# A decoder layer on one core: finer waits for the score banks, a reordered normalization, paced scatters, and fewer idle matrix products

**Profiler page.** How to read it: one execution, slowest core, us unless ns; L and a number is a source line. 1 busy time by engine, 2 the same in 40 slices (tenths; PEclk the granted TensorE clock), 3 DMA queues, 4 the chain that set the end, 5 groups by cost and what they waited for, 6 DMA issues and landing times.

```text
span 593.8 us, 22154 instructions
## 1 busy us (share of the span) xinstructions
PE 531.5 (90%) x7747; PEld 399.3 (67%) x7748; DVE 386.3 (65%) x1275; ACT 335.7 (57%) x870; POOL 347.1 (58%) x475
## 2 busy tenths in 40 slices
PE   5878999999999999998999999969999899999980
PEld 3545565565765665666666767759989799999630
DVE  5758787786777688668686576655665544445095
ACT  2436476665765675676666666636545455555143
POOL 5747487743534864854658356856766544444374
PEclk9969999999999999999999999979999999999995
DMA  5231432142574340340312130021223322222393
GB/s 155 91 108 36 140 100 82 39 153 52 150 212 151 97 125 20 89 136 31 99 38 63 49 105 25 30 51 51 76 76 96 78 65 60 55 57 59 98 254 89
DMA packets 68785, 52.58 MB, mean 89 GB/s; under 512 B 8752, under 2 KB 65077, under 8 KB 68690
## 3 DMA queue, kind: packets, MB, share of 16 engines
q1 hardware_dynamic: 62994, 41.92, 25.9%
q0 software_dynamic: 4352, 8.53, 4.5%
q10 hardware_dynamic: 1344, 0.85, 0.5%
HBM read 33.10 MB, written 18.64 MB: 87 GB/s over the span
## 4 chain that ended last, share of the span: by engine, by line
PE 56%; DVE 20%; issue 9%; POOL 5%; DMA 5%; ACT 3%; SPq 1%; POOLq 0%; ACTq 0%; DVEq 0%
DVE nmp L1307 8%; PE S L1057 8%; PE AV L864 6%; PE ST L830 5%; PE SM L1083 4%; PE AV L1083 4%; PE W L912 4%; PE SM L889 3%; PE ST L836 3%; PE AV L969 2%; DVE onorm L1318 2%; DMA expert_out<-va,ks 2%; PE SM L877 1%; DMA ks<-routed 1%; PE W L934 1%
## 5 line engine op out<-in xcount | busy, mean ns | idle before, releaser
L1128 ACT ACTIVATE prob<-ST 128x512 f32<-128x512 f32 (+1 forms) x256 | 138.2, 591 | 67.1 <-PE ST L836 66.4
L1307 DVE TENSOR_REDUCE nmp<-S 128x4 bf16<-128x308 f32 (+1 forms) x251 | 139.1, 575 | 52.0 <-PE S L796 51.0
L1257 ACT ACTIVATE va<-S,b1s 128x128 f32<-128x128 f32 x284 | 81.0, 368 | 70.5 <-PE S L1057 69.9
L1919 POOL DMA_INDIRECT expert_out<-va,ks x71 | 69.9, 985 | 62.6 <-DVE va L1633 52.8
L830 PE MATMUL ST<-nmt,onesr 32*77 32x128 bf16 (+1 forms) x1024 | 73.9, 219 | 15.8 <-DVE nmp L1307 13.9
L830 PEld LDWEIGHTS ST<-nmt,onesr 32*77 32x77 bf16 (+1 forms) x1024 | 53.5, 102 | 48.8 <-issue 41.8
L864 PE MATMUL AV<-prob,va 77*32 77x128 f32 (+1 forms) x2048 | 83.3, 281 | 0.0
L1057 PE MATMUL S<-va 128*128 128x128 f32 x568 | 77.3, 280 | 2.6 <-DVE va L1620 1.2
L1849 POOL DMA_INDIRECT routed<-pay,dest x64 | 66.5, 1039 | 17.4 <-issue 16.3
L1057 PEld LDWEIGHTS S<-va 128*128 128x128 f32 x568 | 70.4, 195 | 3.8 <-issue 2.8
L864 PEld LDWEIGHTS AV<-prob,va 77*32 77x32 f32 (+1 forms) x2048 | 48.5, 110 | 22.4 <-ACT prob L1128 14.3
(11 more groups left out here) (278 smaller groups left out, 1167.0 us busy)
## 6 DMA issues: line engine op xcount, KB each, us to landing
ks<-routed SPq DMA_DIRECT2D x72, 65.0 KB, 1.9
q2s<-q_parts SPq DMA_DIRECT2D x32, 128.0 KB
qs<-q_parts SPq DMA_DIRECT2D x20, 128.0 KB
ks<-k_parts SPq DMA_DIRECT2D x20, 128.0 KB, 2.7
k2s<-k_parts SPq DMA_DIRECT2D x32, 77.0 KB
xin<-x SPq DMA_DIRECT2D x8, 256.0 KB, 3.9
q_parts<-q2part SPq DMA_DIRECT2D x8, 256.0 KB, 2.1
w1s<-w SPq DMA_DIRECT2D x8, 256.0 KB, 3.8
```

Of the source, the lines that this page charges most:

```text
L1128: act.activation(prob[0:st.keys, j, :], ST[j % 2][0:st.keys, :], ACT.Exp, scale=SCALE).then_inc(s_exp, 1)
L1257: last = act.activation(ht[:, (c + 1) % 4, q, :], S[k][:, q * P:(q + 1) * P], ACT.Gelu, bias=b1s[:, bass.ds(b + q, 1)])
L1307: V.tensor_reduce(nmp[:, st.at % 2, row_tile(p), 0:NB], bank[:, 0:NB * st.keys].rearrange("p (b k) -> p b k", b=NB), AX.X, ALU.max, negate ...
L1919: pool.indirect_dma_start(out=expert_out, out_offset=bass.IndirectOffsetOnAxis(ap=xr[:, at % ROUND, D + 1:D + 2].bitcast(U32), axis=0), in ...
```

**Starting point.**

| what | before |
|---|---|
| time, median of 3 runs (lowest to highest) | 597.28 us (596.65 to 597.36) |
| the profiled execution: its time, its span | 595.95 us, 593.8 us |
| TensorE busy with products | 531.5 us (90% of the span) |
| VectorE, ScalarE, GpSimd busy | 386.3 us, 335.7 us, 347.1 us |
| mean granted TensorE clock | 0.975 of full speed |
| chain that ended last | TensorE 56%, VectorE 20%, issue 9%, GpSimd 5%, DMA 5%, ScalarE 3% |
| the largest single line on that chain | the reduction that takes the maxima (`nmp`), 8% |

**Reference program.**

```python
x = x + attn(layernorm(x))              # rotary positions, softmax over 128 keys, 16 heads
x = x + xattn(layernorm(x), ctx)        # softmax over 77 keys, 16 heads
x = x + ffn(layernorm(x))
# ffn: logits = x @ Wg + bg; the top 2 of 8 experts, softmax over the 2
#      y_e = gelu(x @ W1[e] + b1[e]) @ W2[e] + b2[e]; layer_norm(x + sum of the 2, weighted)
```

**Patch.**

1. The plain scores of a step ahead now come one row tile after the other: all four heads of the first in the first half of the loop, all four of the second in the second half. Each waits only for the maxima that free its own bank, in the middle of the loop, where one wait ahead of the loop covered both banks.
2. VectorE takes all four maxima ahead of the division (`norm_rows`); it adds the residual later in the step.
3. TensorE turns the normalized rows in the next step, after the first half's scores, where it stood at the end of the step; the projection moves to just ahead of the second half's scores. ScalarE copies the turned rows out behind the first two exponentials.
4. GpSimd's scatters wait for TensorE's first or second half of scores of their step.
5. No idle products in a step with a projection (3 were left); 6 are put into each of the first two steps, at the first place.

```diff
+        FIRST_IDLE = 6
...
-                if beside:
-                    if m == 0:
-                        rows_there(beside)
-                    pe.wait_ge(s_max, NJ * beside.at + 2 * m)
+                if beside and m == 0:
+                    rows_there(beside)
+                    if beside.at == AHEAD:
+                        pe.wait_ge(s_max, NJ * AHEAD)
...
+                def beside_scores(b):
+                    p = 2 * m + b // 2
+                    if b % 2 == 0 and (m or beside.at > AHEAD):
+                        pe.wait_ge(s_max, NJ * beside.at + p - 1)
+                    for k in range(2):
+                        score(beside, p, 2 * (b % 2) + k)
...
                     if beside:
-                        score(beside, 2 * m, b)
+                        beside_scores(b)
...
-                    if beside:
-                        score(beside, 2 * m + 1, b)
...
-                if own == 0:
-                    return 3 if st.slot < SEQS else 6
-                return (3, 0)[m]
+                if own:
+                    return 0
+                return 3 if st.slot < SEQS else 6
...
                 shifted(st, 0, after)
                 if last:
-                    projected(last)
+                    rows_turned(last)
                 background(st, 0)
-                if before:
+                if st.at < AHEAD:
+                    dense(FIRST_IDLE, AV[:, 2 * L:4 * L])
+                elif before:
                     dense(idle_at(st, 1), AV[:, 2 * L:4 * L])
...
                 background(st, 1)
+                if last:
+                    projected(last)
                 shifted(st, 1, after)
...
                 values(st, 0)
-                if before:
-                    rows_turned(before)
                 background(st, 3)
...
+                exps(st, 0)
+                exps(st, 1)
                 if last:
                     rows_out(last)
-                exps(st, 0)
-                exps(st, 1)
...
-                if last:
-                    residual(last)
...
                 background(st, 1)
+                if last:
+                    residual(last)
                 if after:
                     maxima(after, 2)
+                    maxima(after, 3)
                 if before:
                     norm_rows(before)
-                if after:
-                    maxima(after, 3)
...
                 for g, i, k in jobs_at(n, ("scatter", place)):
+                    pool.wait_ge(s_st[1], NJ // 2 * n + place + 1)
                     scatter(g, i, k)
```

More of the change, by code:

```diff
@@ L1029, in _ @@
                 step(st)
+            rows_turned(STEPS[-2])
+            values(STEPS[-1], 1)
             projected(STEPS[-2])
-            values(STEPS[-1], 1)
             pe.wait_ge(s_max, NS * NJ)
@@ L1874, in step @@
                 scatters(n, 1)
-                if n in (1, 2):
-                    set_up_values(n - 1)
-                if n == 3:
+                if n in (2, 3):
+                    set_up_values(n - 2)
+                if n == 4:
                     set_up_later()
```

**Effect.** Faster: a run takes 2.9% less time than it did.

The changed kernel is faster: 0.9705 of the time of the kernel before (95% interval 0.9673 to 0.9738), which is 579.1 us where the kernel before took 596.73 us (median of ten), 17.6 us less. Six of its thirteen executions, the profiled one among them, took 586.2 to 596.7 us at a lower mean granted TensorE clock (0.949 to 0.960, the others 0.969 to 0.978) and stand outside that ratio; over ten of the thirteen, five of these among them, the median is 583.74 us. So the gain is not read from the span of the trace (591.4 us) but from stretches up to step 46 in which both traces show the full clock.

What follows compares the result with a forecast made beforehand. The prediction took TensorE's order of work in the 64 attention steps, held up by VectorE, to set the pace. Waits 13 plus idle products 10 minus 12 taken back gave 11 us saved: 586 us, range 576 to 598 us.

Steps and rivals of the forecast that it cites:

- The waits: In attention steps, TensorE's waits for maxima (10.8 us) and divided rows (6.4 us): about 13 us of 17.2 us go.
- the turned rows' new place: Turned rows move into a projection step's first half, where TensorE is full: 6 to 7 us lost.
- The idle products: In the attention steps, 90 fewer idle products at 0.11 us each: about 10 us saved before losses.
- waits for exponentials: New TensorE waits in projection steps, taking back about half of the idle products' saving, 5 us.
- The bound by the exponentials: Next scores need this half's exponentials, so a projection step's second half can shrink by only about 0.4 us.
- The way to the other side: Projection steps without idle products: TensorE pauses, half clock some 40 us, ending near 606 us; chance of slower 0.14.
- GpSimd's slack: The scatters' new wait delays GpSimd, which has slack, so the prediction gave it nothing.

**Why the prediction was right, and what of it was wrong.**

The forecast was 586 us in a range of 576 to 598 us, faster with a chance of 0.78. The kernel came to 0.9705 of 596.73 us, 579.1 us: the direction was right, the gain of 17.6 us larger than the 11 us forecast.

**The main cause** is the new order at the end of a step: VectorE takes all four maxima ahead of the division, and TensorE turns the divided rows a half step later, with the projection, the residual and the copy moved along. With these moves alone, put into the kernel before, the time fell to 0.9856 (595.92 to 587.12 us by medians), half of the whole gain, and 27 of the 64 steps, 19 to 46, in which both traces show the full clock, fell from 148.89 to 141.29 us, 7.60 of the 10.74 us that the whole change took from them. The moves were not tried one by one. Of the rest, with the moves in place, dropping the idle products is worth 2.84 us there (the steps took 140.99 us with them put back), and the finer bank waits 1.49 us (139.64 us without them); these two overlap: with the idle products still in, the finer waits and the scatters' wait together brought 0.30 us (141.29 to 140.99 us). The scatters' wait is worth nothing there (138.25 us without it against 138.15 us). Of what else the whole kernel gained, 5.0 us lie in the first steps, told below.

**The waits: mechanism right, size off.** The prediction took 13 us off for waits and gave back 6 to 7 us for the turned rows' new place, so 6 to 7 us net. Both terms were too small, and the net came out larger. Measured start to start in the 27 steps, 15.57 us left the end of the step and 8.27 us came back. From the first to the last step the moves alone shortened the attention part from 351.09 to 339.38 us, by 11.7 us, in single traces and with 2.5 us of the first steps in it. The sizes failed because the waits were read off a list of idle time, which hides a wait under the last product's modelled end: with the moves alone the listed waits of the 27 steps fell only from 9.4 to 7.9 us. What took the time back was not named either: it is TensorE's wait for the late residual, 7.1 us in the 27 steps after the change, which VectorE adds behind its background work.

**The idle products: right in the changed kernel, and only there.** The prediction counted 5 of their 10 us as gained and 5 as lost to waits for exponentials. With three put back into each projection step of the changed kernel, the 27 steps took 2.84 us more, and the kernel 585.27 us in place of 579.1 us. The price was low: the prediction took 0.11 us for each product, but where a whole group of three goes, 0.42 us goes by its own rows, 0.14 us each. The 48 products of the 27 steps take 6.7 us start to start, and 3.9 us of it came back in other places: 1.7 us in the values ahead of the next scores, where the list has waits for exponentials (1.6 us), 1.5 us behind the turned sums and 0.7 us at the scores. So about half was lost, but only part of it to exponentials. What the prediction did not see is that the gain depends on the moves. With the products dropped alone from the kernel before, nine steps at full clock took 52.09 against 52.19 us, and the kernel became slower, 1.0143.

**The bound by the exponentials held in the one step that was read.** The prediction said that the second half of a projection step could shrink by only about 0.4 us before exponentials bind. That half went from 2.16 us (331.15 to 333.31 us) to 1.86 us (323.76 to 325.62 us), and the next scores started 0.10 us after the exponentials' end.

**The way to the other side was real.** The prediction's strongest counter-case was TensorE pausing without idle products and being granted half its clock for some 40 us, which would end near 606 us. It is what happened when the products alone were dropped from the kernel before (1.0143 of 595.1 us, 603.6 us; half clock for 47.8 us of the 64 steps in the profiled execution, against 10.2 us). The changed kernel is not free of it: in its profiled execution (593.75 us) TensorE was granted half its clock in three stretches of the 64 steps, at 112.5, 279.7 and 334.3 us, 37.6 us together. What starts them is not shown; the last section has the step with the second.

**The first steps were left out of the sum.** From step 0 to step 5 the change saved 34.43 - 26.99 = 7.44 us, while the five steps would save 2.0 us at the later rate of 0.40 us a step. These 5.4 us, read from single traces, are most of the 6.6 us by which the forecast fell short. The granted clock there rose from 0.85 to 1.00; with the moves alone the stretch took 31.95 us at 0.95. Without the six idle products in each of the first two steps it took 26.99 us, without the scatters' wait 27.00 us, with the idle products of the projection steps back 27.15 us and without the finer bank waits 28.27 us, each at clock 1.00, so none of these parts is needed for the full clock. What all these kernels share, and the kernel with the moves alone lacks, is that GpSimd clears the values' buffers for cross-attention one step later, a part of the change that its list leaves out. Before, and with the moves alone, the first clearing fell on VectorE's normalization of a group of rows (`xn`), which took 2.34 us in place of 1.11 us, and TensorE waited 0.9 and 1.6 us for it in place of 0.4 us. That is part of the gain, and the clock fits it in all eight traces: it fell in the first steps of the three kernels with the early clearing and in none of the five others. But in the kernel before it had fallen already at 31.5 us, ahead of that clearing (32.61 us), and the late clearing was not tried alone. So the cause of the clock's gain is open.

**GpSimd's slack.** The prediction gave nothing to the scatters' new wait for TensorE, because GpSimd has slack, and the time without that wait (0.9704 against 0.9705) agrees. The wait does reach TensorE in one step, 1.8 us for GpSimd's normalized rows against 0.9 us without it.

**What to carry to other kernels.**

Before an idle product, or any filler, is taken out, ask what the engine would do in its place: here it stood in a wait for VectorE, so that taking it out brought nothing until the order behind the wait was changed, and then 2.84 us of the 6.7 us that it had held. Where a loop is carried by two engines in turn, put first on the second engine what the first one waits for next (here the maxima), and let the rest of the chain run a half step later. Size such waits by start-to-start times in a stretch where all kernels do the same work at the same clock, not by listed idle time: the same 27 steps separated 1.5 us, where whole executions of one kernel spread over several us.

**What the runs showed of the hardware.**

TensorE's clock fell to its half level (1.2 of 2.4 GHz) without a long pause. In the kernel with the idle products dropped alone the longest single wait in the nine steps ahead of the fall was 1.2 us; the granted clock then was 0.50 from 183 to 196 us, with TensorE busy throughout. The Trainium skill, page TensorE: Matmul & The Clock Gate, section A second HAM failure mode: psum-queue depth-cycling, tells of another kernel, in which short idle times between groups of products make the clock go back and forth. This trace agrees in that the clock went to half six times in the 64 steps; that the short waits are the cause is not shown.

GpSimd's clearing of a buffer holds VectorE up. Before the change GpSimd's fill ran from 32.61 to 34.43 us, and of VectorE's four normalizations of 128x128 values (`xn`, from 32.74 us on) the longest took 1767 ns and the shortest 328 ns; after the change, with no fill beside them, all four took 340 to 343 ns. It is the same in the other kernels: at most 1778 and 1764 ns in the two others with the early fill, and at most 344 ns in those with the late one. The fill, then `xn` before and after (ns: shortest, median, longest; us: first and last start):

```profile
32.61 1.82 POOL L1746 MEMSET va<- 128x2064 f32 x1
```

```profile
L1298 DVE TENSOR_SCALAR xn<-xin,mv,rs x4: 328/956/1767, 32.7 to 34.8; 128x128 f32<-128x128 f32 x4
L1310 DVE TENSOR_SCALAR xn<-xin,mv,rs x4: 340/342/343, 34.0 to 34.7; 128x128 f32<-128x128 f32 x4
```

In one step of the changed kernel the clock went either way. From the turning of the maxima in step 46 to that in step 47 TensorE waits for GpSimd's normalized rows. In single traces, that stretch took 12.00 us at clock 0.58 in the changed kernel (wait 1.8 us), 12.02 us at 0.58 without the first idle products (wait 1.9 us) and 9.20 us at 0.81 with the old score order (wait 1.8 us); with the idle products back it took 7.58 us at 1.00 (wait 1.6 us), and without the scatters' wait 6.86 us at 1.00 (wait 0.9 us). In the kernel before it took 6.30 us at 1.00 (wait 0.3 us), with the moves alone 6.64 us at 1.00 (wait 0.7 us). The changed kernel, then the one without the scatters' wait, windows view:

```profile
277.89:289.89 12.00, 10.16 (x112) 7.89 (x109) 4.84 (x24) 4.91 (x12) 5.97 (x9) 0.58 0.12 36
```

```profile
277.44:284.30 6.86, 5.94 (x112) 4.72 (x109) 3.99 (x19) 4.37 (x11) 4.32 (x7) 1.00 0.21 60
```

That the scatters' wait, by holding GpSimd up, lets the clock fall in this step fits these seven traces; one trace of each kernel does not show it.
